# Attention-output matmuls placed inside the up product, with three smaller moves on VectorE and GpSimd

### What is the reference?

```python
attn = softmax(where(causal, (q @ k.T) * scale, -1e30))     # 4 groups x 4 heads, 128 x 128
out = attn @ v                                              # the attention output changed here
x = x + out.reshape(B, T, C) @ w_out.T
gate = mx_linear(layernorm(x), gate_w)                      # 512 -> 2048, blocks of 32 rounded to fp8
up = mx_linear(layernorm(x), up_w)                          # 512 -> 2048
x = x + mx_linear(silu(gate) * up, down_w)                  # 2048 -> 512
```

### What was edited?

- Attention output: the columns of V's high and low part lie side by side (66 columns). Each head takes two matmuls instead of three, one of 66 columns with P's high part and one of 33 with its low part. The pair of head k is issued ahead of the three up matmuls of k, no longer in a block behind the up product. VectorE adds the two halves with one more reduction (4 x 33 sums of two) ahead of the reciprocal.
- GpSimd: the subtraction that makes P's low part is now ahead of the one that makes h's low part.
- For the first three tiles, the sum of the rotated q and k is made on GpSimd instead of VectorE, during the setup.
- Setup: the scan of the down weights and its exchange come two slots later; at the end of the setup GpSimd and VectorE do their weight tiles ahead of some work of the steps.

```diff
-        o_ps = bk_qo[:, 352:352 + NR * 36].rearrange("p (h d) -> p h d", d=36)
+        o_ps = bk_qo[:, 0:NR * 68].rearrange("p (h d) -> p h d", d=68)
+        osum = bk_qo[:, 288:288 + NR * 34].rearrange("p (h d) -> p h d", d=34)[:, :, 0:KD]
...
+        def vector_adds(b, n):
+            return not isinstance(b, int) or b + n >= 12
...
-        SEEN_AT = (0, 4, 16, 29)
-        TOP_AT = (0, 6, 18, 31)
-        SCALE_AT = (0, 8, 20, 33)
-        SCAN_AT = (0, 8, 21)
+        SEEN_AT = (0, 4, 16, 31)
+        TOP_AT = (0, 6, 18, 33)
+        SCALE_AT = (0, 8, 20, 35)
+        SCAN_AT = (0, 8, 23)
...
             def up(b, c):
...
+                for k in range(KT):
+                    if unit(4):
+                        u, tile = (kc - 4) % 4, pt[(kc - 4) % 2]
+                        both = vboth[((kc - 4) // 4) % 2]
+                        pe.matmul(o_ps[:, k, 0:2 * KD], tile[:, k, :], both[:, u, 0:2 * KD],
+                                  start=k == 0, stop=False, skip_group_check=True)
+                        last = pe.matmul(o_ps[:, k, 0:KD], tile[:, NR + k, :], both[:, u, 0:KD],
+                                         start=False, stop=k == NR - 1, skip_group_check=True)
+                        if k == NR - 1:
+                            last.then_inc(o_ready, 1)
+                    if ffn_live(b, c) and not final(b, c):
+                        last = three(bk_up[:], rows[:, k, :], rows[:, KT + k, :], up_t[:, 0, k, cols],
+                                     up_t[:, 1, k, cols], k == 0, k == KT - 1)
...
             def others(b, c):
...
-                    for n in range(NR):
-                        last = three(o_ps[:, n, 0:KD], tile[:, n, :], tile[:, NR + n, :],
-                                     vh[:, u, :], vl[:, u, :], True, True)
-                    last.then_inc(o_ready, 1)
...
         GpSimd, step:
-                if ffn_live(b, c - 1) and not final(b, c - 1):
-                    ge(pool, hhi_ready, b + c)
-                    nc.gpsimd.tensor_tensor(hdp[:, 1, :], hd, hdp[:, 0, :], ALU.subtract).then_inc(hlo_ready, 1)
-
                 if unit(2):
                     ge(pool, ph_ready, b + kc - 1)
                     nc.gpsimd.tensor_tensor(pp[:, 1, :], sm[kc % 2].rearrange("p h t -> p (h t)"), pp[:, 0, :],
                                             ALU.subtract).then_inc(pl_ready, 1)
+
+                if ffn_live(b, c - 1) and not final(b, c - 1):
+                    ge(pool, hhi_ready, b + c)
+                    nc.gpsimd.tensor_tensor(hdp[:, 1, :], hd, hdp[:, 0, :], ALU.subtract).then_inc(hlo_ready, 1)
...
+                if tile_live(-4) and not vector_adds(b, kc + 4):
+                    nc.gpsimd.tensor_tensor(qc, qc, qs, ALU.add).then_inc(qr_ready, 4)
...
-                early_steps(i - 2, scaled)
+                early_steps(i - 2, early_scaled)
                 early_steps(i - 1, step)
 
+            scaled(-GROUP, GROUP - 1)
             step(0, 0)
...
         VectorE:
-                    v.reciprocal(rsum.unsqueeze(2), o_ps[:, :, HD:KD]).then_inc(rsum_ready, 1)
+                    v.tensor_reduce(osum, o_ps[:, :, 0:2 * KD].rearrange("p h (w d) -> p h d w", w=2), AX, ALU.add
+                                    ).then_inc(osum_ready, 1)
+                    ge(v, osum_ready, b + kc - 3)
+                    v.reciprocal(rsum.unsqueeze(2), osum[:, :, HD:KD]).then_inc(rsum_ready, 1)
...
             for i in range(SLOTS + 4):
                 early_steps(i, scores)
-                if i == SLOTS - 1:
-                    scores(0, 0)
                 setup_item(i)
-                early_steps(i - 1, block_peaks)
+                early_steps(i - 1, tile_peaks)
...
                 early_steps(i, rest)
+                if i == SLOTS - 1:
+                    scores(0, 0)
+                if i == SLOTS:
+                    block_peaks(-GROUP, GROUP - 1)
                 if i == SLOTS + 1:
                     rest(0, 0)
```

More of the change, by code:

```diff
@@ L62, in bass_xattn_ffn @@
     STEPS = B * NK
-    assert T == P and IT == 2 * GROUP and NK == 4 and CK == P and C == 512 and STEPS % GROUP == 0
+    assert T == P and IT == 2 * GROUP and NK == 4 and NR == KT and CK == P and C == 512 and STEPS % GROUP == 0
     KD = HD + 1
@@ L128, in bass_xattn_ffn @@
         parts = [carve16(NQK * 4 * HD).rearrange("p (h w d) -> p h w d", w=4, d=HD) for _ in range(2)]
-        vpart = [[carve16(136)[:, 0:NK * KD].rearrange("p (g d) -> p g d", d=KD) for _ in range(2)]
-                 for _ in range(2)]
+        vboth = [carve16(NK * 68).rearrange("p (g d) -> p g d", d=68) for _ in range(2)]
+        vpart = [(both[:, :, 0:KD], both[:, :, KD:2 * KD]) for both in vboth]
         qkt = [carve16((NR + 1) * P).rearrange("p (h t) -> p h t", t=P) for _ in range(2)]
@@ L266, in bass_xattn_ffn @@
         o_ready = sem("o_ready")
+        osum_ready = sem("osum_ready")
         rsum_ready = sem("rsum_ready")
@@ L623, in up, with unit @@
             def up(b, c):
+                live = not isinstance(b, int)
+                kc = c + LEAD
+                def unit(lag):
+                    return live or 0 <= b + kc - lag < STEPS
                 if ffn_live(b, c):
@@ L627, in up @@
                     ge(pe, hst, 2 * b + 2 * c)
[L628 to L633, removed]
+                if unit(4):
+                    if (kc - 4) % 4 == 0:
+                        ge(pe, v_ready, b + kc - 4 + 4)
+                    ge(pe, pt_in[(kc - 4) % 2], turned(b, kc - 4))
+                    ge(pe, ao_ready, b + kc - 4)
@@ new lines, in up @@
+                for k in range(KT):
+                    if unit(4):
+                        u, tile = (kc - 4) % 4, pt[(kc - 4) % 2]
[9 more added lines that the diff above has]
+                                     up_t[:, 1, k, cols], k == 0, k == KT - 1)
+                        if k == KT - 1:
@@ L634, in up @@
                             last.then_inc(u_ready, 1)
-                    else:
+                if final(b, c):
+                    for half in range(2):
+                        cols = slice(j * 512 + half * HALF, j * 512 + (half + 1) * HALF)
                         for k in range(KT):
-                            last = three(bk_up[:], rows[:, k, :], rows[:, KT + k, :], up_t[:, 0, k, cols],
-                                         up_t[:, 1, k, cols], k == 0, k == KT - 1)
+                            last = three(last_up[half][:, 0:HALF], rows[:, k, :], rows[:, KT + k, :],
+                                         up_t[:, 0, k, cols], up_t[:, 1, k, cols], k == 0, k == KT - 1)
@@ L938, in scaled, with early_scaled @@
                                             ).then_inc(xy_ready, 4)
+            def early_scaled(b, c):
+                if b + c < -1:
+                    scaled(b, c)
             def step(b, c):
@@ L1005, in step @@
                     nc.gpsimd.tensor_tensor(qc, xn, rope_c[:], ALU.mult).then_inc(qc_ready, 4)
+                if tile_live(-4) and not vector_adds(b, kc + 4):
+                    ge(pool, qc_ready, b + kc + 4 + 4)
+                    ge(pool, qs_ready, b + kc + 4 + 4)
+                    nc.gpsimd.tensor_tensor(qc, qc, qs, ALU.add).then_inc(qr_ready, 4)
                 if tile_live(-2):
@@ L1206, in rest @@
                 if unit(4):
+                    u = (kc - 4) % 4
                     ge(v, o_ready, b + kc - 3)
                     ge(v, ao_ready, b + kc - 4)
-                    v.reciprocal(rsum.unsqueeze(2), o_ps[:, :, HD:KD]).then_inc(rsum_ready, 1)
-                if unit(4):
-                    u = (kc - 4) % 4
-                    ge(v, rsum_ready, b + kc - 3)
+                    v.tensor_reduce(osum, o_ps[:, :, 0:2 * KD].rearrange("p h (w d) -> p h d w", w=2), AX, ALU.add
+                                    ).then_inc(osum_ready, 1)
+                    ge(v, osum_ready, b + kc - 3)
+                    v.reciprocal(rsum.unsqueeze(2), osum[:, :, HD:KD]).then_inc(rsum_ready, 1)
                     if u == 0:
                         ge(v, aol_ready, b + kc - 4 - 4)
+                        v.sem_inc(v_waited, 1)
+                    ge(v, rsum_ready, b + kc - 3)
                     v.tensor_tensor(ao[((kc - 4) // 4) % 2][:, u * P:(u + 1) * P].rearrange("p (h d) -> p h d", d=HD),
-                                    o_ps[:, :, 0:HD], rsum.unsqueeze(2).broadcast_to([P, NR, HD]), ALU.mult
+                                    osum[:, :, 0:HD], rsum.unsqueeze(2).broadcast_to([P, NR, HD]), ALU.mult
                                     ).then_inc(ao_ready, 1)
@@ L1245, in rest @@
                     block_peaks(b, c)
-                if tile_live(-3):
+                if tile_live(-3) and vector_adds(b, kc + 3):
                     ge(v, qc_ready, b + kc + 3 + 4)
@@ L1380, in setup_item, with tile_peaks @@
                         make_scalings(n)
+            def tile_peaks(b, c):
+                if b + c < -1:
+                    block_peaks(b, c)
             def norm_scales():
```

### What does the profiler show before the change?

How to read it: one execution, slowest core, us unless ns; L and a number is a source line. 1 busy time by engine, 2 the same in 40 slices (tenths; PEclk the granted TensorE clock), 3 DMA queues, 4 the chain that set the end, 5 groups by cost and what they waited for, 6 DMA issues and landing times.

```text
span 1348.6 us, 26081 instructions
## 1 busy us (share of the span) xinstructions
PE 1225.8 (91%) x7308; PEld 603.4 (45%) x7308; DVE 1112.0 (82%) x2209; ACT 757.1 (56%) x1587; POOL 1039.2 (77%) x969
## 2 busy tenths in 40 slices
PE   0455559999999999999999999999999999999998
PEld 0233334444444444444444444444444444444443
DVE  7999778888888888898888888888888888876554
ACT  1567775565655665555556555655556655553322
POOL 3778897888888888878888888888788888865553
PEclk9975769999999999999999999999999999999999
DMA  9845654666665666556665665566656666654222
GB/s 315 311 112 131 156 107 94 122 131 139 131 133 127 127 128 137 126 131 130 133 127 126 129 131 127 129 138 138 127 128 129 125 133 131 125 123 95 63 63 55
DMA packets 467318, 177.40 MB, mean 132 GB/s; under 512 B 431936, under 2 KB 436416, under 8 KB 466240
## 3 DMA queue, kind: packets, MB, share of 16 engines
q1 hardware_dynamic: 467264, 176.77, 59.1%
HBM read 55.05 MB, written 16.78 MB: 53 GB/s over the span
## 4 chain that ended last, share of the span: by engine, by line
PE 70%; POOL 4%; DVE 4%; issue 3%; DMA 1%; ACT 1%; DVEq 0%; SPq 0%; POOLq 0%; ACTq 0%
PE bk_gate L707 7%; PE bk_gate L709 7%; PE bk_gate L708 7%; PE bk_acc L707 7%; PE bk_acc L709 7%; PE bk_acc L708 7%; PE bk_up L708 7%; PE bk_up L707 7%; PE bk_up L709 7%; PE bk_row L707 2%; PE bk_row L709 2%; PE bk_row L708 2%; PE bk_s L669 2%; DMA area<-area 1%; POOL area L966 1%
## 5 line engine op out<-in xcount | busy, mean ns | idle before, releaser
L782 ACT ACTIVATE bk_ht<-area 128x512 f32<-128x512 f32 x127 | 76.4, 601 | 285.6 <-POOL area L989 285.6
L971 POOL TENSOR_TENSOR area<-area 128x512 f16<-128x512 f32 x127 | 146.9, 1157 | 98.9 <-ACT area L828 98.9
L966 POOL TENSOR_TENSOR area<-area 128x512 f32<-128x512 f32 x127 | 134.5, 1059 | 108.4 <-DVE area L1158 108.2
L707 PE MATMUL bk_acc<-down_t,area 128*128 128x512 f16 x512 | 194.1, 379 | 2.9 <-DMA area<-area 2.9
L707 PE MATMUL bk_gate<-gate_t,area 128*128 128x512 f16 x512 | 194.8, 380 | 1.8 <-DMA area<-area 1.1
L708 PE MATMUL bk_gate<-gate_t,area 128*128 128x512 f16 x512 | 194.8, 380 | 0.0
L709 PE MATMUL bk_gate<-gate_t,area 128*128 128x512 f16 x512 | 194.7, 380 | 0.0
L707 PE MATMUL bk_up<-up_t,area 128*128 128x512 f16 x512 | 194.4, 380 | 0.0
L708 PE MATMUL bk_up<-up_t,area 128*128 128x512 f16 x512 | 194.3, 379 | 0.0
L709 PE MATMUL bk_up<-up_t,area 128*128 128x512 f16 x512 | 194.1, 379 | 0.0
L709 PE MATMUL bk_acc<-down_t,area 128*128 128x512 f16 x512 | 194.0, 379 | 0.0
(11 more groups left out here) (211 smaller groups left out, 2772.1 us busy)
## 6 DMA issues: line engine op xcount, KB each, us to landing
area<-in_x_dram SPq DMA_DIRECT2D x64, 256.0 KB, 3.0
area<-area SPq DMA_TRANSPOSE x577, 3.1
x_scratch<-area SPq DMA_DIRECT2D x32, 256.0 KB, 2.2
area<-x_scratch SPq DMA_DIRECT2D x32, 256.0 KB, 3.0
out_dram<-area SPq DMA_DIRECT2D x32, 256.0 KB, 2.2
gate_t<-in_L_ffn_gate_w_dram SPq DMA_DIRECT2D x4, 1024.0 KB, 9.5
up_t<-in_L_ffn_up_w_dram SPq DMA_DIRECT2D x1, 4096.0 KB, 19.2
down_t<-in_L_ffn_down_w_dram SPq DMA_DIRECT2D x1, 4096.0 KB, 21.1
```

The lines of the kernel that those rows point to most:

```text
L707: pe.matmul(dst, lhs_hi, rhs_hi, start=start, stop=False)
L966: nc.gpsimd.tensor_tensor(blocks(hd), blocks(yq[(c - 1) % 2]), spread(hm[(c - 1) % 2], NB), ALU.mult).then_inc(hd_ready, 1)
L971: nc.gpsimd.tensor_tensor(hdp[:, 1, :], hd, hdp[:, 0, :], ALU.subtract).then_inc(hlo_ready, 1)
```

### What were the times without the change?

| | before |
|---|---|
| time, median of 3 runs | 1347.01 us (1346.64 to 1347.71) |
| time of the profiled execution | 1350.38 us |
| its span in the profile | 1348.6 us |
| TensorE matmul busy | 1225.8 us, 91% |
| VectorE busy | 1112.0 us, 82% |
| GpSimd busy | 1039.2 us, 77% |
| ScalarE busy | 757.1 us, 56% |

### What was predicted before the run?

TensorE was taken to bound the kernel from about 200 us on. From 1347 us, 11 came off for narrow matmuls and 1 for the setup, and 1 was added for new waits: 1336 us, range 1329 to 1343.5.

### What happened to the run time?

About level: a run takes 0.31% more time than it did.

| | before | after |
|---|---|---|
| time, median of 5 runs | 1346.64 us (1346.22 to 1347.71) | 1350.88 us (1349.58 to 1353.62) |
| ratio to before | | 1.0031, 95% interval 1.0019 to 1.0042: slower |
| time of the profiled execution | 1350.38 us | 1349.58 us |
| its span | 1348.6 us | 1347.8 us |
| TensorE busy | 1225.8 us | 1219.5 us |

The account below looks back on a forecast made before the run.

Parts of the forecast that it names:

- TensorE sets the time from 200 us on: From about 200 us to the end, shortening TensorE's stream shortens the kernel, as long as VectorE and GpSimd keep up.
- The narrow matmuls take 0.215 us a step instead of 0.31, 11 us saved: Attention output on TensorE: about 0.095 us less a step, 11 us over 116 steps.
- The reduction takes 0.37 us: VectorE's new reduction of 264 elements takes about 0.37 us; its load rises from 7.7 to 8.1 us a step.
- 1.1 us of slack on VectorE shrink to 0.7, and 1 us of new waits in all: Between VectorE's scaling of the peaks and the next up product, slack falls to 0.7 us; new waits add 1 us.
- The move of narrow matmuls: Attention-output matmuls on TensorE were expected to take about 0.215 us a step, also between wide ones.
- GpSimd's new order lets its scaling start earlier and helps: In each step P's 1.2 us subtraction fills GpSimd's 0.78 us wait; the next scaling and VectorE's rounding start earlier.
- The setup saves 0 to 2 us: Setup: rotated sums moved to GpSimd, new reductions on VectorE and weight tiles first together save 0 to 2 us.
- The strongest way to the other side: VectorE late in tile-work steps, TensorE waiting 0.15 us a step, setup 2 us longer: 1355 us; slower given 0.09.

### Why was the prediction wrong?

The main cause of the outcome: VectorE's new reduction, in the one step of four that was already full, and the narrow matmuls placed ahead of the end of the up product, make the next gate product but one wait. This heavy step is the one in which VectorE also makes a residual sum, statistics and the rounding of the next input. The waits cost about 1.0 us in eight steps, by estimate 15 us over the 116 steps concerned. With the reduction left out everywhere (V's low part is then not added) the kernel took 1337.46 us, 0.8% less than before; with it left out in the heavy step alone 1340.33 us, 0.6% less; with the eight narrow matmuls in one block behind the up product, and the reduction kept, 1342.11 us, 0.4% less; the change as made is 0.31% slower.

A third part belongs to it: VectorE's rounding of the next input takes 0.69 us or up to 1.5, by when it starts against a GpSimd operation. It takes 1.47 us in the heavy step of the changed kernel, 1.14 before, 0.82 with the reduction left out in the heavy step alone and 0.75 with the block behind the up product. So these two runs took this delay away too, and how much of their gain is due to the reduction or the place alone isn't parted.

- **TensorE sets the time from 200 us on.** This held before the change, and its stream got shorter as forecast. What failed is the condition attached to it, that VectorE keeps up.
- **The narrow matmuls take 0.215 us a step instead of 0.31, 11 us saved.** Measured 0.22 us, among wide ones and in a block, instead of 0.30: 0.08 a step, 9 us over 116 steps. The size was off by 2 us. The Trainium skill ("TensorE: Matmul & The Clock Gate", section "Back-to-back issue gap") puts a floor of about 25 ns under matmuls of up to 64 columns, which the 0.026 us of a 33-column matmul in the kernel before bear out; in a pair with a 66-column one, between wide ones, it costs 0.029 here.
- **The reduction takes 0.37 us.** Measured 0.43, and 0.46 with the hand-over to the reciprocal. A small miss.
- **1.1 us of slack on VectorE shrink to 0.7, and 1 us of new waits in all.** This is the step that failed. The slack was read at the up product of an ordinary step. The one that ends first is at the gate product behind the heavy step: from the heavy step's up product VectorE's list, four exponentials and the tanh on ScalarE and one more VectorE operation lead to it, and in the kernel before it left 0.52 us there (1.26 us from that operation's start to gate, where at 0.74 gate waits). The change put 0.16 us on the start of the list and 0.66 on its length (0.46 of the reduction, 0.33 of the longer rounding, less 0.13 elsewhere), and TensorE's own two steps became 0.16 shorter: 0.16 + 0.66 + 0.16 - 0.52 = 0.46 us of waiting at this one gate, with less at two others. In all, new waits were not 1 us but about 15.
- **The move of narrow matmuls was priced only by TensorE.** Their place counted for 0.9 us in eight steps: one block ahead of the up product, with no alternation, ran at 1.0025 of before, as slow as the woven pairs; one behind it at 0.9962. All eight stand in front of what the heavy step's list starts with, so it starts 0.22 us later, and TensorE's own waits for them stand there too. With the block behind, the list was also 0.58 us shorter, because the rounding fell from 1.47 to 0.75 us.
- **GpSimd's new order lets its scaling start earlier and helps.** It did start earlier, by 1.3 and 1.9 us in the two heavy steps of eight, but in the first of them it met VectorE's rounding of the next input, which then took 1.47 us in place of 1.14. With the old order put back this operation took 0.69 us, and the kernel 1349.56 us, a ratio of 1.0013 against 1.0031. So the order rather cost 0.1 to 0.2% than helped; the intervals of the two ratios overlap slightly (1.0003 to 1.0022 against 1.0019 to 1.0042).
- **The setup saves 0 to 2 us.** It saved 4 to 5: with the old setup the kernel took 1357.2 us, a ratio of 1.0067 against 1.0031, and the fourth step started 4.2 us later. GpSimd's additional sums did not hold it up.
- **The strongest way to the other side**, TensorE waiting 0.15 us a step, is what happened, with 0.13 us; the better setup kept the time at 1351 and off the 1355 us forecast for it.

The account: 9 us saved on TensorE, 4 to 5 in the setup, 15 lost to the waits in the steady part. The trace of the changed kernel also shows 1.8 us of waiting for VectorE ahead of the scores of one early step, up to 231.8 us, which the kernel before doesn't have. That makes it about 3 us slower, where 4.2 were measured; the rest lies within what single executions differ by (1349.58 to 1353.62 us) and isn't explained further.

### What carries over to other kernels?

Work moved onto an engine that is 82% busy has to be priced in the fullest step of its cycle, at the wait that ends last behind it, and not by its mean load or at an ordinary step: a reduction of 0.43 us, left out in one step of four, was worth 0.9% here. Small work on the bottleneck engine may belong behind the result that another engine waits for, not ahead of it; 0.22 us ahead of or behind the up product made 0.6 to 0.7% here, in part through the rounding that then met GpSimd otherwise. When an operation moves in time on GpSimd, look at which two-input VectorE operation it will now meet.

### What did the runs show of the hardware that was not expected?

- The same VectorE operation, 128x512 with a float32 and a float16 input in SBUF and a float16 output, took 0.69 us or 1.49 us by when it started against GpSimd's. Started 0.08 to 0.21 us behind GpSimd's scaling, in the changed kernel, it took 1.38 to 1.52 us; started 0.12 to 0.21 us ahead of it, with the block behind the up product, it took 0.71 to 0.81, and the scaling 1.50 in place of 1.05. Meanwhile the products of up and gate and the two rounding operations, with one input of the two in PSUM, kept to 0.68 to 0.70 us in the same steps.
- A 33-column matmul between a 66-column one and a wide one cost 0.029 us, and a 66-column one 0.030, where twelve of 33 columns in a row cost 0.026 each. Two matmuls for each head in place of three saved 27% of their time (0.30 to 0.22 us), not a third, and woven among wide ones they cost no more than in a block.
- A sum of 4 x 33 pairs out of PSUM took 0.43 us on VectorE, over half of what 512 elements take (0.69).
